# Cross attention: the product with the values in two parts for each four units, in place of three

### What is the reference?

```python
scores = jnp.einsum('bsgrd,btgd->bgrst', xq, xk) / math.sqrt(HEAD_DIM)
scores = scores + mask
probs = jax.nn.softmax(scores.astype(jnp.float32), axis=-1).astype(q.dtype)
out = jnp.einsum('bgrst,btgd->bsgrd', probs, xv)
```

### What was edited?

Before, TensorE issues quarter r = 0 behind unit 0 of a four, r = 1 behind unit 1, and r = 2 with the last chunk behind unit 2. After it, r = 0 and r = 1 are issued behind unit 1, r = 2 and the last chunk behind unit 2. Nothing else differs.

```diff
                     prev = (it, qt - 1, s) if qt else (it - 1, QT - 1, 1 - s)
                     none = isinstance(it, int) and it == 0 and qt == 0
-                    if not none and j < 3:
-                        values(*prev, j)
-                        if j == 2:
-                            values(*prev, 3)
+                    if not none and j in (1, 2):
+                        values(*prev, 2 * j - 2)
+                        values(*prev, 2 * j - 1)
                     if j == R - 1:
                         last_chunk(it, qt)
```

### What does the profiler show before the change?

How to read it: one execution, slowest core, us unless ns; L and a number is a source line. 1 busy time by engine, 2 the same in 40 slices (tenths; PEclk the granted TensorE clock), 3 DMA queues, 4 the chain that set the end, 5 groups by cost and what they waited for, 6 DMA issues and landing times. The chain is left out here.

```text
span 3263.3 us, 66181 instructions
## 1 busy us (share of the span) xinstructions
PE 3033.4 (93%) x20536; PEld 2260.4 (69%) x20536; DVE 2375.7 (73%) x5371; ACT 2092.9 (64%) x3974; POOL 476.0 (15%) x388
## 2 busy tenths in 40 slices
PE   7999999789997996999999999999999999999677
PEld 6887888566665785776776767777767677777445
DVE  6444442389998434888888888888888888888678
ACT  2111110389998102998898889888888898899222
POOL 1210220000000001121121112211111121110320
PEclk9999999899999998999999999999999999999887
DMA  5443433699998787112121212121212121210502
GB/s 178 140 133 119 129 120 94 170 217 221 219 222 230 215 253 191 33 47 53 37 62 45 55 35 64 47 53 38 61 45 55 34 65 42 58 46 14 152 0 103
DMA packets 334051, 334.06 MB, mean 102 GB/s; under 512 B 17680, under 2 KB 251856, under 8 KB 333392
## 3 DMA queue, kind: packets, MB, share of 16 engines
q1 hardware_dynamic: 333776, 330.40, 37.7%
HBM read 229.67 MB, written 100.66 MB: 101 GB/s over the span
## 5 line engine op out<-in xcount | busy, mean ns | idle before, releaser
L1135 PE MATMUL d_T<-d_ident,d_prob 128*128 128x128 f32 x6144 | 854.0, 276 | 0.8 <-ACT d_PT L1229 0.8
L1218 ACT ACTIVATE d_prob<-d_prob,d_nmax 128x1608 f32<-128x1608 f32 x512 | 835.9, 1633 | 18.6 <-DVE d_nmax L1283 18.6
L1135 PEld LDWEIGHTS d_T<-d_ident,d_prob 128*128 128x128 f32 x6144 | 744.8, 143 | 56.2 <-ACT d_PT L1235 3.2
L1229 ACT ACTIVATE d_PT<-d_T 128x512 f32<-128x512 f32 x1024 | 597.1, 594 | 219.3 <-PE d_T L1135 217.0
L1283 DVE CUSTOM_DVE_ANT_0 d_prob<-d_SC,cross_mask 128x804 f32<-128x804 f32 x512 | 509.7, 996 | 273.1 <-PE d_SC L1118 259.9
L1118 PE MATMUL d_SC<-cross_K,d_Q 128*128 128x402 f32 x2048 | 649.2, 398 | 59.3 <-issue 42.8
L1283 DVE CUSTOM_DVE_ANT_0 d_prob<-d_SC,cross_mask,d_nmax 128x804 f32<-128x804 f32 x512 | 535.9, 1047 | 1.6 <-PE d_SC L1118 0.8
L1118 PEld LDWEIGHTS d_SC<-cross_K,d_Q 128*128 128x128 f32 x2048 | 312.3, 192 | 305.6 <-issue 188.3
L1157 PE MATMUL d_O<-d_PT,d_V 128*32 128x512 f32 x3072 | 411.3, 608 | 0.3 <-ACT d_PT L1235 0.3
L649 ACT ACTIVATE b_prob<-b_prob,b_nmax 128x128 f32<-128x128 f32 (+3 forms) x512 | 283.6, 555 | 132.6 <-DVE b_nmax L704 132.0
L1294 DVE COPY d_PT<-d_T 128x512 f32<-128x512 f32 x512 | 351.3, 686 | 8.6 <-PE d_T L1135 8.6
(11 more groups left out here) (177 smaller groups left out, 3981.5 us busy)
## 6 DMA issues: line engine op xcount, KB each, us to landing
cross_kraw<-in_ctxT SPq DMA_DIRECT2D x128, 201.0 KB, 3.8
a_wraw<-in_wqkvT SPq DMA_DIRECT2D x48, 512.0 KB, 6.1
qk_hi<-a_st_hi SPq DMA_DIRECT2D x64, 256.0 KB, 2.4
qk_lo<-a_st_lo SPq DMA_DIRECT2D x64, 256.0 KB, 2.3
b_Q<-qk_hi SPq DMA_DIRECT2D x64, 256.0 KB, 4.7
b_Q<-qk_lo SPq DMA_DIRECT2D x64, 256.0 KB, 6.1
b_K<-qk_hi SPq DMA_DIRECT2D x64, 256.0 KB, 7.9
b_K<-qk_lo SPq DMA_DIRECT2D x64, 256.0 KB, 8.4
```

Source lines behind the costliest of these rows:

```text
L1135: last = nc.tensor.transpose(T[:, b, c * P:(c + 1) * P], prob[:, n % RING, (4 * g + c) * P:(4 * g + c + 1) * P], ident[:, :])
L1218: nc.scalar.activation(prob[:, n % RING, :], prob[:, n % RING, :], ACT.Exp, bias=nmax[:, s, 1, n:n + 1], scale=-1.0, accum_out=rsum[:, s, ...
L1229: nc.scalar.activation(PT[:, qt % 2, 4 * g:4 * g + 4, j * P:(j + 1) * P], T[:, slot_of(use), :].rearrange("p (c t) -> p c t", t=P), ACT.Co ...
```

### How long did it take before?

| | |
|---|---|
| median of 3 runs | 3264.92 us |
| span of the profiled execution | 3263.3 us |
| PE busy | 3033.4 us (93%) |
| DVE busy | 2375.7 us (73%) |
| ACT busy | 2092.9 us (64%) |
| scores matmuls (L1118) | 649.2 us, 2048, mean 398 ns |
| transposes (L1135) | 854.0 us, 6144, mean 276 ns |
| values matmuls (L1157) | 411.3 us, 3072, mean 608 ns |
| 1400 to 2900 us: PE, DVE, ACT busy | 1457.24, 1246.77, 1302.19 of 1500 us |

### What was expected?

TensorE sets the pace in the cross attention, but must wait for VectorE in unit 1 after the change. The sum was 113 x 0.48 - 15 x 0.16 = 52 us, giving 3317 us, range 3290 to 3338 us.

### What happened to the run time?

The kernel now needs 1.9% more time.

The changed kernel takes 3326.64 us (median of 4 runs, 3321.71 to 3327.35), against 3263.67 us for the kernel before (4 runs, 3261.26 to 3265.86): 63 us more, a ratio of 1.0187 with an interval of 1.0173 to 1.0202. The work is the same, 20536 matmuls before and after. The whole difference lies in the cross attention: from the first transposes of an output (L1171) to the last it takes 1769.1 us in place of 1705.0 us. The spans of the two profiled executions lie only 56 us apart (3319.6 and 3263.3 us), since the stages ahead, which the change does not touch, happened to take 7 us less in the changed one: its cross attention begins at 1277.9 us, that of before at 1284.7 us.

A forecast was written before the change was run, and what follows sets the result against it.

The forecast's parts named there:

- the change would be a loss: Cross attention, units 0 and 1: lost cover for VectorE outweighs the saving of joining; chance of slower 0.86.
- 0.48 us for each of 113 fours: Cross attention: unit 2 begins at 1820.67 in place of 1820.19, and the 0.48 us is not won back.
- wait once, for VectorE's second reduction of unit 0: Second scores product of unit 1: TensorE would come at about 1817.2 and has to wait until 1817.84.
- the time from there on as fixed: Behind the wait in unit 1: 0.99 us to the values, then 1.00 + 0.84 us for two quarters.
- hung VectorE's start on TensorE's transposes of the output: Unit 0: VectorE's start hangs on TensorE's own transposes of the output, so it can't drift earlier.
- the turn into and out of the narrow tiles: Values product on TensorE: a turn costs about 0.16 us; joining two quarters saves one, 0.16 us for each four.
- a wait of 0.64 us: Second scores product of unit 1: TensorE's wait for its bank, from about 1817.2 until 1817.84.
- The loop turns: In some 15 of 128 fours, behind a loop turn, TensorE begins late: no wait, 0.16 us gained each.
- The rival: A turn between tile shapes costs TensorE more than 0.64 us, for instance 0.7: near 3257 us; faster by over 0.2%: 0.08.

### Why was the prediction right, and which term of it was off?

**The cause.** The forecast said that the change would be a loss, since TensorE has its values product in unit 0 to do while VectorE finishes the previous four, and without it must wait for VectorE to read the scores banks. That is what happened: 63 us more (3326.64 us against 3263.67 us). The main cause is that wait, and three runs show it. VectorE's finish of a four (the sum of the output's four parts and the division by the sum of the exponentials) takes 1.19 us. With most of it left out, so that it took 0.47 us, the changed kernel took 3236.5 us, 90 us less, while the same cut took only 10 us from the kernel before. With the finish made only 0.40 us shorter a typical four of the changed kernel became 0.39 us shorter, and the kernel took 3283.8 us. And with the two joined quarters put behind unit 0 in place of unit 1, where they cover the finish, the kernel took 3252.7 us, 74 us less than the change.

**The size.** The forecast summed 52 us and gave 3317 us, with a range of 3290 to 3338 us; the measured time lies inside. It had 0.48 us for each of 113 fours; the trace has 0.56 us (12.94 to 13.50 us), and 0.59 us in the mean over the 112 fours that cross no loop turn: 112 x 0.59 = 66 us, less 3 us in the 13 fours that do cross one (the forecast had 15 of them).

**Which wait ends last.** The forecast let TensorE wait once, for VectorE's second reduction of unit 0, and wrote the time from there on as fixed. The rows agree that this wait ends last: the second scores product of unit 1 starts 0.07 us behind the end of that reduction, and unit 2 begins 2.86 us later (forecast 0.99 + 1.84 = 2.83 us). The missing 0.08 to 0.1 us are mostly the 0.07 us from VectorE's end to TensorE's start, which the forecast left out, and 0.03 us in the two steps behind it.

One step on the way there was missing in the forecast, and one is less sure than it was told. The forecast had no wait at the first scores product of unit 1, and that is where most of the time is lost: TensorE would come to it 2.06 us behind the first product of unit 0, at 1815.79 in the times of the kernel before, and VectorE reads that bank until 1816.27:

```profile
1815.27 1.00 DVE L1283 CUSTOM_DVE_ANT_0 d_prob<-d_SC,cross_mask 128x804 f32<-128x804 f32 x1
```

The missing wait did not show in the sum, because the later wait sets the time. The forecast also hung VectorE's start on TensorE's transposes of the output. In the timeline of the changed kernel these end at 1825.64 (1824.99 + 0.65) and the finish begins at 1825.75, but VectorE is not idle ahead of it: its own reduction of unit 3 ran until then (from 1824.78, 1.05 us), so the rows do not tell which of the two it waits for. VectorE works through from its first reduction of unit 3, which had waited 0.89 us for the scores that began at 1822.40. By either way the start goes back to TensorE, so the conclusion that it can't drift earlier holds.

**The term that was mis-sized: the turn into and out of the narrow tiles.** The forecast priced it at 0.16 us, from a quarter that took 1.00 us between the first values matmul and the next scores. That measure begins too late: the idle 0.17 us of the weight loads ahead of the first values matmul belong to the turn too, and were counted as part of a bare unit (2.23 us). With the pair behind unit 0 a bare unit takes 2.07 us and a unit with the pair 4.08 us; a unit with one quarter takes 3.23 us. So the second quarter costs 0.85 us and the first 1.16 us, and a turn costs about 0.31 us, twice the forecast. The Trainium skill's page TensorEngine Tiling (Array Packing), under Key Properties of its tiling modes, says that a change of tiling mode drains TensorE; the rows agree in so far as a turn into 32-column tiles and back has a price, 0.31 us.

The error did no harm here, since TensorE arrives earlier and only waits longer: by the starts it is held up 0.53 us in unit 0 (2.59 us in place of 2.06) and 0.32 us between the products of unit 1 (1.58 in place of 1.26), 0.85 us in all, of which the join gives back 0.31. The forecast had a wait of 0.64 us and 0.16 us back. Both differ by much, their difference by little, because the end of the wait was taken from VectorE's rows and not from TensorE's.

**The loop turns.** The forecast had no wait in the fours that cross a turn of the loop, and 0.16 us gained in each. Their mean went from 17.97 to 17.76 us (13 fours), but they scatter from 16.2 to 18.5 us before and from 16.5 to 19.1 us after, so this neither shows nor refutes the 0.16 us. Most of the scatter is TensorE's clock. Two rows of the kernel before, the same quarter of values behind a loop turn:

```profile
1832.95 1.93 PE L1157 MATMUL d_O<-d_PT,d_V 128*32 128x512 f32 x8
...
2050.47 1.06 PE L1157 MATMUL d_O<-d_PT,d_V 128*32 128x512 f32 x8
```

Around the first the granted clock was 0.50 (1832 to 1834 us, the level of 1.2 GHz); TensorE had taken up work at 1829.97 behind a pause of 3.07 us, and the four took 17.89 us. Around the second, with work taken up at 2048.23 behind a pause of 3.02 us, it was 1.00 (2.4 GHz), and the four took 16.24 us. The whole term is 2 to 3 us of the 63.

**The rival.** The forecast's way to the other side was that a turn costs more than the wait, with 3257 us. A turn costs 0.31 us and the wait is 0.85 us, so it did not come near. With the wait nearly gone the sign turns round: with VectorE's finish cut to 0.47 us the kernel with two parts took 3236.5 us and the one with three 3251.3 us.

### What carries over to other kernels?

Work on the busiest engine is not only a load, it is also cover: before moving a piece, look at what the other engines do in the stretch that it leaves, and write down when the buffer that the next instruction needs comes free. When two engines hand banks to each other with a depth of one, time the new schedule from the end of the slower engine's chain, not from the busy engine's own arrival; then an error in the busy engine's prices cancels, as long as that engine still arrives first. A joined product is worth having, but it belongs where the other engine is behind (here unit 0), not where the two are level.

### What did the runs show of the hardware that was not expected?

A turn of TensorE from 128-column work to 32-column tiles and back costs about 0.31 us (4.08 us for a unit with two joined quarters and 2.07 us for a bare one, 6.15 us, against twice 3.23 us). About half of it lies ahead of the first narrow weight load, as 0.17 us of idle labelled "issue", where a reader who measures from the first values matmul misses it.

VectorE's reduce with 512 elements to 128 took 0.69 us, with 128 to 128 it took 0.29 us, and the next instruction started 0.20 us behind its start.
